# Splitting rotary q and k into halves with k's first, moving the blank rows' stores to SyncE, and reordering the opening of a block kernel

### What is the reference?

```python
# x: (16, 256, 128) float32
sa, ca, ga, sb, cb, gb = six parts of (silu(c) @ wmod)          # per batch
ga, gb = sign * maximum(abs, 0.25)
h = layernorm(x) * (1 + ca) + sa
q, k, v = h @ WQ.T + bq, h @ WK.T + bk, h @ WV.T + bv           # 16 heads of 8
q, k = rope(q), rope(k)               # [x1*cos - x2*sin, x1*sin + x2*cos]
attn = softmax(causal(q @ k.T / sqrt(8))) @ v
x = x + ga * (attn @ Wo.T + bo)
h = layernorm(x) * (1 + cb) + sb
p = softmax(h @ router_w.T); top 2 of 8, shares scaled to sum 1
y = sum over the two: share * (gelu(h @ w_fc[e] + b_fc[e]) @ w_proj[e] + b_proj[e])
out = x + gb * y
```

### What does the change do?

- The products that were paired as straight q and k (`qk`) and rotated q and k (`rot`) are paired as k (`kr`: straight and rotated) and q (`qr`). Turning, rope sum, high part and low part are each done for k and then for q, as instructions of half the size. k's low part moves from slot 6 of VectorE to the head of slot 5.
- SyncE stacks k (three copies), then q's high parts and zero row (three), spreads k (four), and then copies q's low part (one).
- The blank tiles, before 16 indirect stores by GpSimd, are plain stores by SyncE at a row that it loads as a value: group 0 in step 15, group 1 ahead of the load of row tile 40.
- In the opening x of the first batch is loaded first, its statistics and normalisation lead VectorE's program, the loads are counted by three semaphores instead of one, TensorE runs step -2 before the tables and the gates, and masks and gates are done in slot 7 of step -1.
- The clears are reordered; those of `k_diags` are cut in four each, and `shifts`, `v_wides` and the second `k_diags` are cleared in slot 5 of step -1.

```diff
 USES = {
     0: [('sh3', -1)],
-    1: [('attnT', -2), ('qk', 1)],
-    2: [('rot', 1)],
+    1: [('attnT', -2), ('kr', 1)],
+    2: [('qr', 1)],
...
-PAD_AT = {1: 0, 4: 1, 7: 2, 8: 3, 10: 4}
-PAD_LATER_AT = {1: 5, 3: 6, 4: 7}
+PADS_FROM = 40
...
+            sp.dma_start(x_in[0][:], x_v[0]).then_inc(x_loaded[0], 16)
             for dst, src in ((c_s[:], c_t), (wmod_s, wmod)):
                 sp.dma_start(dst, src).then_inc(S["loaded_a"], 16)
-            sp.dma_start(x_in[0][:], x_v[0]).then_inc(x_loaded[0], 16)
-            sp.dma_start(ident_s[:], ident).then_inc(S["loaded_b"], 16)
-            for dst, src in (
-                (causal_s[:], causal), (wqkv_s[:], wqkv), (bqkv_s[:], bqkv.broadcast_to([P, 384])),
-                (cos_s, cos), (sin_s, sin),
-            ):
+            for dst, src in ((wqkv_s[:], wqkv), (ident_s[:], ident)):
+                sp.dma_start(dst, src).then_inc(S["loaded_q"], 16)
+            for dst, src in ((bqkv_s[:], bqkv.broadcast_to([P, 384])), (cos_s, cos), (sin_s, sin)):
                 sp.dma_start(dst, src).then_inc(S["loaded_b"], 16)
+            sp.dma_start(x_in[1][:], x_v[1]).then_inc(x_loaded[1], 16)
+            sp.dma_start(causal_s[:], causal).then_inc(S["loaded_m"], 16)
             for dst, src in ((wo_s[:], wo), (bo_s[:], bo.broadcast_to([P, D])), (router_s[:], router)):
                 sp.dma_start(dst, src).then_inc(S["loaded_o"], 16)
 
+            def pad(group):
+
+                sp.wait_ge(S["pads_ready"], group + 1)
+                for e in range(EXPERTS):
+                    at = sp.value_load(pad_rows[:, group, e:e + 1], min_val=0, max_val=(SORTED_TILES - 1) * P)
+                    sp.dma_start(sorted_dram[bass.ds(at, P), :], blank_s[:].bitcast(F32)).then_inc(padded_sem[group], 16)
+
             def emit(s):
 
-                if s.has(3):
+                if s.has(3) and s.t > -2:
 
                     s.wait(sp, S["z_done"], 1, 2, 2)
                     sp.dma_start(x_in[(s.t + 1) % 2][:], x_v[s.t + 3]).then_inc(x_loaded[(s.t + 1) % 2], 16)
                 if s.t == -2:
 
-                    sp.wait_ge(S["zeroed"], 9)
+                    sp.wait_ge(S["zeroed"], 3)
                     sp.dma_start(shift_rows_of(k_stack), rows[:].rearrange("p n r -> p (n r)")[0:8, 0:GROUPS * T].rearrange(
                         "p (g t) -> p g t", g=GROUPS)).then_inc(S["ones_in"], 16)
-                if s.t == -1:
+                if s.t == 0:
+
                     sp.wait_ge(S["gate_done"], 4)
                     sp.dma_start(gate_dram, gate_row[:]).then_inc(S["gate_out"], 16)
                 if s.has(-1):
@@ -489,20 +495,29 @@
                 def stack_k():
 
                     if s.has(1):
-                        s.wait(sp, S["low_done"], 1, 1, 1)
+                        s.wait(sp, S["low_done"], 1, 2, 1)
                         s.wait(sp, S["k_spread"], 0, SPREAD, SPREAD)
                         for n, part in enumerate((high, low, high)):
                             sp.dma_start(way(k_stack, n), part[:, 1, :].bitcast(F32)).then_inc(S["k_stacked"], 16)
 
-                def stack_q():
+                def stack_q_high():
 
                     if s.has(1):
+                        s.wait(sp, S["high_done"], 1, 2, 2)
+                        if s.t == -1:
+                            sp.wait_ge(S["zeroed"], 5)
                         s.wait(sp, S["score_mm"], -1, UNITS, UNITS)
                         q = q_stack[(s.t + 1) % 2]
-                        for n, part in enumerate((high, high, low)):
-                            sp.dma_start(way(q, n), part[:, 0, :].bitcast(F32)).then_inc(S["stacked"], 16)
+                        for n in range(2):
+                            sp.dma_start(way(q, n), high[:, 0, :].bitcast(F32)).then_inc(S["stacked"], 16)
                         sp.dma_start(shift_rows_of(q), zero_row[:].bitcast(F32).rearrange("p (o t) -> p o t", o=1).broadcast_to([8, GROUPS, T])
                                      ).then_inc(S["stacked"], 16)
+
+                def stack_q_low():
+
+                    if s.has(1):
+                        s.wait(sp, S["low_done"], 1, 2, 2)
+                        sp.dma_start(way(q_stack[(s.t + 1) % 2], 2), low[:, 0, :].bitcast(F32)).then_inc(S["stacked"], 16)
 
                 def spread_k():
 
@@ -510,13 +525,19 @@
                         s.wait(sp, S["k_stacked"], 1, 48, 48)
                         if s.t == -1:
                             sp.wait_ge(S["ones_in"], 16)
+                            sp.wait_ge(S["zeroed"], 9)
+                        if s.t == 0:
+                            sp.wait_ge(S["zeroed"], 18)
                         for w in range(4):
                             at = slice(ROWS * w, ROWS * (w + 1))
                             sp.dma_start(k_diag[(s.t + 1) % 2][at, :, w, :].bitcast(F32), k_stack[at].bitcast(F32)).then_inc(S["k_spread"], 16)
 
                 stack_k()
-                stack_q()
+                stack_q_high()
                 spread_k()
+                stack_q_low()
+                if s.t == B - 1:
+                    pad(0)
...
             for m in range(ALL_ROW_TILES):
+                if m == PADS_FROM:
+                    pad(1)
...
+            for t, v in ((half_s[:], -0.5), (k_stack[:].bitcast(F32), 0.0), (rows[:].rearrange("p n r -> p (n r)")[0:8, 0:GROUPS * T], 1.0),
+                         (zero_row[:].bitcast(F32), 0.0), (q_stacks[:].bitcast(F32), 0.0)):
                 nc.gpsimd.memset(t, v).then_inc(S["zeroed"], 1)
...
+            def clear_rest():
+
+                nc.gpsimd.memset(shifts[:].bitcast(F32), 0.0).then_inc(S["zeroed"], 1)
+                nc.gpsimd.memset(v_wides[:], 0.0).then_inc(S["zeroed"], 1)
+                pool.wait_ge(S["zeroed"], 11)
+                for n in range(2):
+                    nc.gpsimd.memset(v_wide[n][:, :, :, DK:DK + 1], 1.0).then_inc(S["zeroed"], 1)
+                nc.gpsimd.memset(chosen[:], 0.0).then_inc(S["zeroed"], 1)
+                for g in range(GROUPS):
+                    nc.gpsimd.memset(k_diags[:, 1, g].bitcast(F32), 0.0).then_inc(S["zeroed"], 1)
...
-                def rope_sum():
+                def rope_sum(c, name):
 
                     if s.has(1):
-                        s.wait(pool, S["rot_turned"], 1, 2, 2)
-                        s.wait(pool, S["low_done"], 0, 1, 1)
-                        nc.gpsimd.tensor_tensor(roped[:], turned_a[:], turned_b[:], ALU.add).then_inc(S["roped_done"], 1)
+                        at = slice(c * T, (c + 1) * T)
+                        s.wait(pool, S[f"{name}_turned"], 1, 2, 2)
+                        s.wait(pool, S["low_done"], 0, 2, 2 - c)
+                        nc.gpsimd.tensor_tensor(roped[:, at], turned_a[:, at], turned_b[:, at], ALU.add).then_inc(S["roped_done"], 1)
 
                 wide = [P, TILES, D]
                 for n in range(UNITS):
                     if n in SELECT_AT:
                         keep_causal(*SELECT_AT[n])
+                    if n == 3:
+                        rope_sum(1, "kr")
                     if n == 4:
-                        rope_sum()
+                        rope_sum(0, "qr")
+                    if n == 5 and s.t == -1:
+                        clear_rest()
...
-            steps(emit)
+            emit(Step(-2))
+            for g in range(GROUPS):
+                nc.gpsimd.memset(k_diags[:, 0, g].bitcast(F32), 0.0).then_inc(S["zeroed"], 1)
+            steps(emit, -1)
...
-            dve.wait_ge(S["loaded_b"], 96)
-            nc.vector.tensor_copy(mask_b[:], causal_s[:, 0, :]).then_inc(S["masks_ready"], 1)
...
+            first = Step(-2)
+            first.slot_wait(dve, x_loaded, 2)
+            statistics(first, 2, x_in[0], stats, moments, "stats_done", "moments_done")
...
+            normalise(first, 2, x_in[0], moments, rstd, z, "rstd_done", "z_done", "zt_done")
+
+            bias_p = turned_a[:].rearrange("p (n c) -> p n c", n=4)
+            table_p = turned_b[:].rearrange("p (n c) -> p n c", n=4)
+            dve.wait_ge(S["loaded_q"], 32)
+            for n in range(2):
+                permute(wqk_s[:, n, :], wqkv_s[:, n * D:(n + 1) * D])
+                permute_halves(wqk_s[:, 2 + n, :], wqkv_s[:, n * D:(n + 1) * D])
...
+            def gates_and_masks():
+
+                dve.wait_ge(S["loaded_m"], 16)
+                nc.vector.tensor_copy(mask_b[:], causal_s[:, 0, :]).then_inc(S["masks_ready"], 1)
...
-                nc.vector.tensor_scalar(pad_slots[:, group], base[:], row_of[:, 0:1], None, ALU.add).then_inc(S["pads_ready"], 1)
+                nc.vector.tensor_copy(pad_rows[:, group], base[0:1]).then_inc(S["pads_ready"], 1)
...
-                def turn_with(name, dst, at, sem_name):
+                def turn_with(name, c):
 
                     bank = misc[BANK[name]]
                     s.wait(dve, S[f"{name}_mm"], 1, 1, 1)
-                    s.wait(dve, S["roped_done"], 0, 1, 1)
+                    s.wait(dve, S["roped_done"], 0, 2, 2 - c)
```

(108 more changed lines are left out.)

101 lines of the change are left out of this document (39 added, 62 removed), and 1 row of the table freed.

### What did one profiled run look like?

How to read it: one execution, slowest core, us unless ns; L and a number is a source line. 1 busy time by engine, 2 the same in 40 slices (tenths; PEclk the granted TensorE clock), 3 DMA queues, 4 the chain that set the end, 5 groups by cost and what they waited for, 6 DMA issues and landing times.

```text
span 638.5 us, 13283 instructions
## 1 busy us (share of the span) xinstructions
PE 498.3 (78%) x3982; PEld 391.1 (61%) x3982; DVE 385.8 (60%) x1153; ACT 301.7 (47%) x862; POOL 366.7 (57%) x502
## 2 busy tenths in 40 slices
PE   0636878788888878868888887865899999979960
PEld 0414555565565556646656655643799999979950
DVE  3437557758668658758768666883254564425742
ACT  0003345445344335435345344433677888758740
POOL 8102235435476476575486484587268777765762
PEclk9999799989789889989989888995899999989995
DMA  4031253162352361461452452411222333226622
GB/s 122 11 93 59 65 136 88 39 189 79 89 176 75 97 178 57 115 177 34 139 158 67 116 137 41 123 61 39 61 57 69 85 79 77 71 68 172 197 58 98
DMA packets 70100, 61.51 MB, mean 96 GB/s; under 512 B 10329, under 2 KB 63197, under 8 KB 70032
## 3 DMA queue, kind: packets, MB, share of 16 engines
q1 hardware_dynamic: 63408, 50.08, 29.5%
q0 software_dynamic: 5056, 9.54, 4.5%
q10 hardware_dynamic: 1568, 1.05, 0.6%
HBM read 26.45 MB, written 13.04 MB: 62 GB/s over the span
## 4 chain that ended last, share of the span: by engine, by line
PE 44%; SPq 15%; DVE 13%; DMA 11%; issue 7%; POOL 6%; ACT 2%; DVEq 0%; POOLq 0%; ACTq 0%
PE ps_sc L1381 9%; DMA k_diags<-k_stack 7%; PE misc L1555 5%; PE ps_max L1389 5%; PE ps_pv L1389 5%; SPq L503 4%; SPq L515 4%; SPq L495 4%; PE ps_pv L1511 4%; DVE maxima L1208 3%; PE ps_max L1452 2%; DVE z L968 2%; PE ps_sc L1480 2%; PE ps_max L1459 2%; DVE low L1166 2%
## 5 line engine op out<-in xcount | busy, mean ns | idle before, releaser
L819 ACT ACTIVATE probs<-ps_sc 128x512 f32<-128x512 f32 x192 | 114.3, 596 | 205.3 <-PE ps_sc L1480 160.5
L1208 DVE TENSOR_REDUCE maxima<-ps_max 128x2 f32<-128x512 f32 (+1 forms) x192 | 130.9, 684 | 108.9 <-PE ps_max L1461 54.6
L688 POOL TENSOR_SCALAR_AFFINE_SELECT probs<-probs 128x512 f32<-128x512 f32 x128 | 83.3, 656 | 55.3 <-ACT probs L819 54.2
L675 POOL DMA_INDIRECT results<-after_k,row_in x78 | 78.1, 1001 | 48.6 <-DVE after_k L982 32.8
L785 ACT ACTIVATE after_k<-ps_sc,after_k 128x128 f32<-128x128 f32 x312 | 98.4, 374 | 0.3 <-PE ps_sc L1381 0.3
L1381 PE MATMUL ps_sc<-x_in,after_k 128*128 128x128 f32 x624 | 84.9, 280 | 0.8 <-ACT x_in L791 0.8
L1381 PEld LDWEIGHTS ps_sc<-x_in,after_k 128*128 128x128 f32 x624 | 77.8, 196 | 1.6 <-ACT x_in L791 1.5
L625 POOL DMA_INDIRECT sorted_rows<-rows,slots x64 | 65.4, 1021 | 14.7 <-issue 8.6
L1480 PE MATMUL ps_sc<-q_stacks,k_diags 128*128 128x256 f32 x256 | 67.2, 347 | 2.0 <-DMA q_stacks<-shift_t 1.9
L1511 PE MATMUL ps_pv<-probs,v_wides 128*32 128x256 f32 (+1 forms) x1024 | 60.1, 356 | 5.5 <-POOL probs L688 5.5
L1452 PE MATMUL ps_max<-k_diags,q_stacks 128*128 128x512 f32 x64 | 31.3, 489 | 37.1 <-DMA k_diags<-k_stack 36.4
(11 more groups left out here) (159 smaller groups left out, 959.4 us busy)
## 6 DMA issues: line engine op xcount, KB each, us to landing
k_diags<-k_stack SPq DMA_DIRECT2D x64, 128.0 KB, 2.7
gate_now<-gate_rows SPq DMA_DIRECT2D x16, 320.0 KB, 4.1
row_in<-sorted_rows SPq DMA_DIRECT2D x78, 65.0 KB, 1.9
k_stack<-high SPq DMA_DIRECT2D x32, 128.0 KB, 2.1
q_stacks<-high SPq DMA_DIRECT2D x32, 128.0 KB
x_in<-in_x SPq DMA_DIRECT2D x16, 128.0 KB, 3.5
k_stack<-low SPq DMA_DIRECT2D x16, 128.0 KB, 2.2
q_stacks<-low SPq DMA_DIRECT2D x16, 128.0 KB
```

What stands on the lines that cost most here:

```text
L675: nc.gpsimd.indirect_dma_start(result_dram, bass.IndirectOffsetOnAxis(ap=row_in[m % RING][:, D + 1:D + 2].bitcast(U32), axis=0), y_out[m % ...
L688: nc.gpsimd.affine_select(four, four, [[0, 4], [1, P]], ALU.is_ge, 0.0, base=0, channel_multiplier=-1).then_inc(S["causal_done"], 1)
L819: nc.scalar.activation(probs[:, g % 2, c], ps_sc[u % 2][:], ACT.Exp, scale=SCALE).then_inc(S["exp_done"], 1)
L1208: nc.vector.tensor_reduce(to, of, AX, ALU.max).then_inc(S["max_done"], 1)
```

### What were the times without the change?

| what | before |
|---|---|
| time, median of three runs | 640.41 us |
| time of the profiled execution | 640.35 us |
| its span in the profile | 638.5 us |
| TensorE busy (weight loads beside it) | 498.3 us, 78% (391.1 us) |
| VectorE, ScalarE, GpSimd busy | 385.8, 301.7, 366.7 us |
| mean granted TensorE clock | 0.93 |
| first score product of the first batch | at 44.94 us |
| chain that ended last, by engine | TensorE 44%, SyncE's queue 15%, VectorE 13%, DMA 11%, issue 7%, GpSimd 6% |

### What was expected?

Different things bound three stretches: VectorE's late, serial opening, TensorE's wait for k_diags in the steps, GpSimd alone at the end of attention. Terms of -13, -19 and -4 us gave 640.4 - 36 = 604 us, 8 in 10 between 592 and 620.

### Did it help?

Change in run time: -6.7%.

| what | before | after |
|---|---|---|
| time, median | 638.44 us (10 runs) | 596.62 us (590.96 to 601.85, 10 runs) |
| ratio, 95% interval | | 0.9326 [0.9288, 0.9364] |
| span of the profiled execution | 638.5 us | 594.0 us |
| TensorE, VectorE, ScalarE, GpSimd busy | 498.3, 385.8, 301.7, 366.7 us | 491.9, 390.9, 303.3, 354.1 us |
| mean granted TensorE clock | 0.93 | 0.926 |

What follows compares the result with a forecast made beforehand.

Steps and rivals of the forecast that it cites:

- The opening: Start of the kernel: first statistics and z need one load and five clears, first k_stack copy at about 21 us: -13 us.
- The blank rows: End of attention, 411 to 438 us: GpSimd alone is the chain, blank scatters 6.0 us; SyncE takes them: -4 us.
- the second group: Blank stores of the second group, in the row tiles: they lie under TensorE-bound tiles, so moving them is worth nothing.
- other GpSimd work would fill part of the room: End of attention: the reason given for counting -4 us of the 6.0 us of blank scatters.
- The steps: Steady attention steps of 22.4 us: TensorE's wait for k_diags, 1.9 us a step, mostly goes: -1.3 us in 15 steps, -19 us.
- low for k comes ahead of the maxima of slot 5, about 2.4 us earlier: Steady steps, VectorE: k's low part is done about 2.4 us earlier, so TensorE's k_diags wait should mostly go.
- The strongest way to be slower: SyncE stalls in order on q's high part or blanks; steps grow 1.5 us each: about 650 us; slower overall given 0.02.

### Why was the prediction right, and which of its terms were not?

The forecast was 604 us (592 to 620); 596.6 us was measured, 0.9326 of before. The cause of the 41.8 us is three parts of nearly equal weight, each shown by a kernel that takes back one of them: with the opening of before the changed kernel takes 611.3 us (+14.7), with the blank rows stored by GpSimd again 610.9 us (+14.3), with k and q turned and cut together and SyncE's old order 607.5 us (+10.8). These add up to 39.8 us. By the ratios each part is 2.5 to 2.9% (0.9612, 0.9584 and 0.958 of before against 0.9326), together 8.0% where the whole change gave 6.7%, with intervals of up to 1% to either side of each; within that the parts neither help nor hinder one another. That the total came within 8 us of the forecast is in part luck: one term was too small by 8 us or more, and another was too large, or right for a reason that does not hold.

- **The opening** was put at -13 us: the chain of loads, permutes, gates and only then statistics becomes one in which the first statistics wait for one load. Right: the statistics start at 3.08 us instead of 24.05, the first copy of the stacks was expected at about 21 us and is issued at 20.75, and the first score product moves from 44.94 to 30.87 us, by 14.1 us. About 2.4 us of these belong to k being turned and cut ahead of q: with only the opening put back, the first score product stands at 42.5 us. With the old opening the steps (22.98 us) and the tiles (189.2 us) are the changed kernel's, so a late start is never made good.
- **The blank rows** were put at -4 us, and "worth nothing" for the second group. This was the term most undersized: 12.1 us in the profiles of before and after (7.7 at the end of attention, 4.4 in the tiles), and 14.3 us between the medians when they are put back. The first group's eight indirect stores took 8.2 us together of a GpSimd that alone made up the chain at the end of attention (411 to 438 us), the last of them landing just ahead of the load of the first row tile. The stretch from the last step's first product to the first tile fell from 38.3 to 30.7 us, by 7.7 us of the 8.2; the reasoning that other GpSimd work would fill part of the room had no row behind it. The second group was judged by the engine that is busy in the tiles, TensorE, instead of by the wait that ends there: SyncE loads no row of the second group before its blanks have landed, GpSimd issued the last of them at 561.5 us, and TensorE then stood 3.80 us for a row (566.4 us). The forecast had seen only that such stores lie beside products, not who waits for the last.
- **The steps** were put at -19 us, 1.3 in each of 15, and the two profiles do show -18.4 (24.15 to 22.93 us a step). But the size comes out for another reason than the one given. The step of the argument that failed is "low for k comes ahead of the maxima of slot 5, about 2.4 us earlier", taken as the gain. SyncE does start its copies earlier, 11.35 us into the step instead of 13.17 with k's low part back in slot 6, by 1.8 us; but that kernel takes 596.7 us, the same. At the head of slot 5 the low part holds up the shift of the second group by 0.8 us, and TensorE's wait for shifts goes from 8.8 to 19.8 us: most of the time given at the step's start is taken again at the shift and at smaller waits, and TensorE's idle time in the 15 steps is 52.2 us instead of 55.1.
- **What the change did gain in the steps** comes from k and q going through the engines as halves of 256 columns, k first (the copies start 13.2 us into the step instead of 13.6), and from q's low part being the last copy instead of a spread of k (2.2 us instead of 2.5 from the last copy's issue to the next step). With k and q together and the old order of copies the kernel takes 607.5 us and TensorE is idle for 62.0 us of the steps, with halves and the old order 602.3 us and 57.9 us, with both 596.7 us and 55.1 us. Of these two gains the first is just clear of noise and the second is not.
- **The 18.4 us of the profiles** are more than the 10.8 us that undoing this part costs by the medians (16 by the ratios). Part of the difference goes with the clock and not with the change: the steps of before and those with k and q together do the same work, yet TensorE was busy for 296.5 us in the one trace and for 290.2 us in the other, at mean granted clocks of 0.93 and 0.94. TensorE's idle time fell by 13.6 us from before to the changed kernel, and 9.8 of these come back with k and q together.
- **Better than the change** is the same low part in the same slot, but behind the shift: 586.8 us, 0.9183 of before, with an interval that does not touch that of the changed kernel. Only the order of these instructions differs, so it is the cause; how it works is not shown. TensorE's wait for the shifts falls to 7.9 us, but its idle time in the steps stays at 51.9 us, and the 6.0 us between the steps of the two profiles are 5.7 us of products at a higher granted clock (0.96 against 0.94).
- **The strongest way to be slower** was a SyncE that stalls in order, on q's high part or on the blanks. Neither was seen: its eleven copies take 7.45 us a step where they took 7.57, and the eight blanks 8.4 us in step 15, in which it has no stacks to copy.

### What carries over to other kernels?

When the last wait of a loop is removed by moving an instruction to an earlier place on a busy in-order engine, look at what now stands behind it: compare the next waits before and after, and try it behind the short chain that feeds the critical engine (here, behind one reduce and two small operations instead of ahead of them, the same instruction made the kernel 9.8 us faster). Compare idle time and granted clock as well as stage lengths: two profiles with the same work in the steps differed by 6.2 us in TensorE's busy time, with mean granted clocks of 0.93 and 0.94. Small stores on the engine that forms the chain count nearly in full (eight of about 1 us each were worth 7.7 us here), and a transfer that opens a whole stage is judged by when its last piece lands, not by how busy the neighbours are. A fixed start-up chain is worth its whole length, so load and compute first what the first long chain needs.

### What did the runs show of the hardware?

- Clears hold up VectorE, and cutting them did not reliably let it in. In the changed kernel the first instruction on z took 3.39 us instead of 0.34; it began at 6.06 us and ended as the last of four GpSimd clears of 0.94 us did, which ran back to back from 5.76 to 9.37 us. Before, a cast of VectorE took 3.74 us beside one clear of 3.50 us. In step -1 the casts beside four clears of 1.02 us took 0.88 and 0.81 us and ended as the first of the four did, so there VectorE did get in between. The Trainium skill, "SBUF — State Buffer", "SBUF: two separate sides", has GpSimd and some kinds of VectorE instruction share a port pair as an exclusive lock that is held for a whole instruction; the blocking in this trace agrees with it, but by that rule alone the wait should have ended with the first clear, after 0.64 us, and not with the fourth. Who gets the pair next was not tried.
- A store of a blank tile, 128 rows of 520 bytes, took GpSimd 0.96 to 1.26 us as an indirect one. SyncE needs 1.05 us for each too (8.42 us for eight, each with a load of its row number of 0.27 us), so nothing was gained in the work itself: it moved to an engine with room. Issued by SyncE, a blank tile landed after 1.8 us.
